# Column-tiled sums of a three-layer bias network: two groups at a time in every second group

## The edit

The sums of groups g - 2 and g - 1 are issued one after the other in groups with an even g, and none in groups with an odd g; the two last sums follow the last group. H2 has four buffers in place of two, so that a group's outputs stay until its sums are made.

```diff
-        H2 = [at(a, 2048).rearrange("p (i f) -> p i f", i=4) for a in (40976, 8192)]
+        H2 = [at(a, 2048).rearrange("p (i f) -> p i f", i=4) for a in (40976, 8192, 26384, 28432)]
...
-                    nc.scalar.activation(H2[g % 2][:, n, :], ps[:, bank(4 * g + n), :], ACT.Relu, bias=v("b1")).then_inc(s_h2_act, 1)
+                    nc.scalar.activation(H2[g % 4][:, n, :], ps[:, bank(4 * g + n), :], ACT.Relu, bias=v("b1")).then_inc(s_h2_act, 1)
...
-                    nc.vector.tensor_scalar(H2[g % 2][:, n, :], ps[:, bank(4 * g + n), :], v("b1"), 0.0, ALU.add, ALU.max).then_inc(s_h2_dve, 1)
+                    nc.vector.tensor_scalar(H2[g % 4][:, n, :], ps[:, bank(4 * g + n), :], v("b1"), 0.0, ALU.add, ALU.max).then_inc(s_h2_dve, 1)
...
                 for k in range(BKEYS):
-                    ins = mm(ps[32 * k:32 * k + 32, 7, :], SEL[:, g, :], H2[g % 2][:, k, :], start=(g == 0), stop=(g == GROUPS - 1))
+                    ins = mm(ps[32 * k:32 * k + 32, 7, :], SEL[:, g, :], H2[g % 4][:, k, :], start=(g == 0), stop=(g == GROUPS - 1))
...
                 if ahead:
                     first_layer(it, g + 1)
-                last_layer(it, g - 1)
+                if g % 2 == 0:
+                    last_layer(it, g - 2)
+                    last_layer(it, g - 1)
                 second_layer(it, g, 2)
                 second_layer(it, g, 3)
...
                 group(TURNS - 1, g, ahead=g < GROUPS - 1)
+            last_layer(TURNS - 1, GROUPS - 2)
             last_layer(TURNS - 1, GROUPS - 1)
```

## The program it belongs to

```python
pos = grid_q[None, :, None, :] - grid_kv[:, None, :, :]
bias = jnp.sign(pos) * jnp.log(jnp.abs(pos) + 1.0)
bias = jax.nn.relu(bias @ cpb_w0 + cpb_b0)      # 2 -> 128
bias = jax.nn.relu(bias @ cpb_w1 + cpb_b1)      # 128 -> 128
bias = bias @ cpb_w2 + cpb_b2                   # 128 -> 1
...
attn = jax.nn.softmax(sim + bias, axis=-1)
```

## Baseline

| | |
|---|---|
| median of the runs | 4982.69 us |
| profiled execution, its own time | 4977.72 us |
| span of its trace | 4975.9 us |
| TensorE busy | 4263.3 us (86%) |
| VectorE busy | 3605.8 us (72%) |
| ScalarE busy | 2698.0 us (54%) |
| 600 to 1200 us: TensorE, VectorE, ScalarE busy | 600.00, 511.67, 452.43 us |
| the same stretch: granted TensorE clock | 1.00 |

### One profiled run, no edit

The page is one execution under the profiler, slowest core; times in us unless marked ns, Lnnn a source line. Parts: engine busy times, 40 slices in busy tenths (PEclk is TensorE's granted clock), DMA queues, the critical chain, the costliest instruction groups (busy, mean ns, idle before and its releaser), DMA issues.

```text
span 4975.9 us, 69730 instructions
## 1 busy us (share of the span) xinstructions
PE 4263.3 (86%) x22656; PEld 2580.9 (52%) x22656; DVE 3605.8 (72%) x7728; ACT 2698.0 (54%) x3576; POOL 791.8 (16%) x381
## 2 busy tenths in 40 slices
PE   3899999999999999999769995789874777877773
PEld 2555555555555555555328873445432555655653
DVE  7688888888888888888533222334355999999997
ACT  1677777777777777777421122234321556555564
POOL 1122222222222222222020000000010212221122
PEclk7999999999999999999879996899987777787786
DMA  1000000000000000000120000000000000000000
GB/s 43 2 3 2 3 2 3 2 3 2 3 2 3 3 2 3 2 3 2 35 76 1 1 9 0 17 14 13 22 38 20 3 4 4 4 2 4 4 4 5
DMA packets 39950, 45.63 MB, mean 9 GB/s; under 512 B 20152, under 2 KB 29371, under 8 KB 38591
## 3 DMA queue, kind: packets, MB, share of 16 engines
q1 hardware_dynamic: 39152, 43.90, 2.9%
q10 hardware_dynamic: 720, 0.68, 0.0%
HBM read 35.76 MB, written 8.80 MB: 9 GB/s over the span
## 4 chain that ended last, share of the span: by engine, by line
PE 65%; issue 23%; DVE 5%; POOL 3%; ACT 3%; DMA 1%; DVEq 0%; ACTq 0%; SPq 0%; POOLq 0%
PE psum L1644 12%; PE psum L1655 10%; PE psum L1646 10%; PE psum L1645 9%; PE psum L1810 3%; PE psum L1630 3%; POOL late L700 3%; PE psum L1731 2%; PE psum L1730 2%; PE psum L1732 2%; PE psum L1843 2%; PE psum L1787 1%; PE psum L1724 1%; PE psum L1857 1%; DVE arena L1095 1%
## 5 line engine op out<-in xcount | busy, mean ns | idle before, releaser
L1150 DVE SCALAR_TENSOR_TENSOR h_parts<-psum,h_parts 128x1024 fp32r<-128x1024 f32 x1024 | 1206.4, 1220 | 345.5 <-ACT h_parts L758 345.5
L758 ACT ACTIVATE h_parts<-psum 128x1024 fp32r<-128x1024 f32 x1024 | 994.9, 1024 | 554.7 <-PE psum L1630 554.7
L1644 PE MATMUL psum<-h_parts,w_parts 128*128 128x512 f32 x2044 | 900.3, 440 | 2.5 <-DVE h_parts L1150 2.5
L1646 PE MATMUL psum<-h_parts,w_parts 128*128 128x512 f32 x2044 | 807.8, 395 | 0.0
L1645 PE MATMUL psum<-h_parts,w_parts 128*128 128x512 f32 x2044 | 800.1, 391 | 0.0
L659 POOL TENSOR_TENSOR arena<-arena 128x1024 bf16<-128x1024 bf16 x256 | 487.9, 1906 | 1872.6 <-PE psum L1630 1206.2
L1157 DVE TENSOR_SCALAR arena<-psum,vec 128x512 f32<-128x512 f32 x1024 | 740.5, 751 | 2.7 <-PE psum L1646 1.2
L764 ACT ACTIVATE arena<-psum,vec 128x512 f32<-128x512 f32 x1024 | 699.8, 692 | 5.8 <-PE psum L1646 2.7
L1644 PEld LDWEIGHTS psum<-h_parts,w_parts 128*128 128x128 f32 x2044 | 382.0, 187 | 612.0 <-issue 450.7
L1655 PE MATMUL psum<-arena 128*32 128x512 f32 x4096 | 545.5, 605 | 0.9 <-ACT arena L764 0.9
L1646 PEld LDWEIGHTS psum<-h_parts,w_parts 128*128 128x128 f32 x2044 | 383.7, 188 | 90.4
(11 more groups left out here) (293 smaller groups left out, 5445.2 us busy)
## 6 DMA issues: line engine op xcount, KB each, us to landing
arena<-feature_parts SPq DMA_DIRECT2D x512, 2.2 KB
arena<-in_mlp_w SPq DMA_DIRECT2D x2, 4096.0 KB, 15.2
arena<-in_qkv_a SPq DMA_DIRECT2D x8, 768.0 KB, 4.3
arena<-in_x SPq DMA_DIRECT2D x4, 1024.0 KB, 9.8
position_bias<-arena SPq DMA_DIRECT2D x256, 16.0 KB
arena<-position_bias SPq DMA_DIRECT2D x8, 512.0 KB, 3.5
arena<-in_f_q_w SPq DMA_DIRECT2D x1, 4096.0 KB
out_x<-arena SPq DMA_DIRECT2D x16, 256.0 KB, 2.3
```

The costliest lines, as they stand in the source:

```text
L758: nc.scalar.activation(h1[:, g % 2, 0, two, :], ps[:, two, :], ACT.Relu).then_inc(s_hi_done, 1)
L1150: nc.vector.scalar_tensor_tensor(h1[:, g % 2, 1, two, :], ps[:, two, :], 0.0, h1[:, g % 2, 0, two, :].bitcast(F32), ALU.max, ALU.subtract) ...
L1644: mm(z, w1p[:, 0, :], hi, start=True, stop=False)
L1646: mm(z, w1p[:, 1, :], hi, start=False, stop=True).then_inc(s_z2_done, 1)
```

## A guess before measuring

It took a 4.37 us three-engine loop to bound odd groups and TensorE even ones; 0.78 to 0.93 us over 256 pairs made 200 to 238 us more, with 5192 us predicted, range 5150 to 5232 us.

## Timing with the edit

Slower: a run takes 3.9% more time than it did.

The changed kernel takes 5178.36 us (median of 4 runs, 5172.94 to 5185.15), where the kernel before took 4984.58 us beside it: 193.8 us more, a ratio of 1.0389 with a 95% interval of 1.0374 to 1.0403. All of it lies in the bias network: from the first to the last start of a first layer (L1630) 2244.3 us passed before (147.0 to 2391.3) and 2438.4 us pass after (149.2 to 2587.6), 194.1 us more.

A forecast was written before the change was run, and what follows sets the result against it.

The forecast's parts named there:

- Loop and TensorE balanced to 0.07 us: Before the second layer: three-engine loop of 4.37 us and TensorE's own work nearly equal, a waiting matmul taking 0.30 against 0.23 us.
- The odd group keeps its period: Odd groups, losing 1.00 us of sums: TensorE runs out of work about a microsecond early, waits, period stays 4.37 us.
- The even group grows by the second set of sums, less the wait that goes: Even groups, TensorE the limit: 0.85 to 1.00 us of sums less 0.07 us of waiting, 0.78 to 0.93 us longer.
- The saved change of tiling gives nothing back: Odd groups: the saved change of tiling lies ahead of a wait, so it gains 0 us.
- The rival, that TensorE alone sets the period: Weight load's wait is slack; some 0.2 us per pair saved, about 4930 us; chance of faster by over 0.2%: 0.06.
- The buffers cost nothing: Second-layer output buffers: the extra ones cost no time, and ScalarE and VectorE do the same work.

## Looking back

### Why the prediction was right

**The main cause.** The kernel became 194 us slower because the sums were moved from groups that could not become shorter to groups that could only become longer. Each group's first layer on TensorE, its high parts on ScalarE (the relu, written as fp32r), its low parts on VectorE (the relu less the high part) and two tiles of its second layer on TensorE form a loop of 4.37 us; TensorE's own work filled that loop almost exactly. After the change an odd group still lasts 4.38 us, with TensorE idle for 0.80 us before the second layer, and an even group lasts 5.15 us. The measured proof: 0.69 us of useless matmuls added to each odd group left the time at 5179.12 us, while the same matmuls added to each even group took it to 5348.0 us, 169.6 us more than the 5178.36 us of the change; and cutting the parts on ScalarE and VectorE into smaller pieces, with TensorE's work unchanged, took it down to 5087.57 us.

**Loop and TensorE balanced to 0.07 us: held.** The prediction read this from two rows of the kernel before: a weight load released by VectorE's low parts, and a matmul of 0.30 us where its neighbour took 0.23 us. In that kernel TensorE was busy for 600.00 of the 600 us from 600 to 1200 us, and from 600 to 1800 us the chain that ended last ran along TensorE alone; by these TensorE would have been the only bound. The Trainium skill ("Trainium Kernel Development and Optimization", Performance Expectations) calls matmul busy time a bad metric for how close a kernel is to roofline, as matmuls are pipelined. This case agrees: with TensorE 100% busy, a wait for VectorE was already a bound of the period, as the odd group shows.

**The odd group keeps its period: held.** A period of 4.37 us was said, and 4.38 us measured. TensorE was to run out of work about a microsecond early; the wait of the weight load grew from 0.24 to 1.23 us, by 0.99 us.

**The even group grows by the second set of sums, less the wait that goes: held, at the lower end.** 0.85 to 1.00 us was taken for the second set, an estimate for which the prediction showed no row at its lower end; both sets take 1.85 us in the chain, so the second costs 0.85 us. With the 0.07 us of waiting that go, the group should last 4.37 + 0.85 - 0.07 = 5.15 us, which is what the timeline shows.

**The saved change of tiling gives nothing back: held.** The sums run in column tiles, the matmuls around them do not, and two sets made together need one change of tiling less. Two sets of sums apart take 2 x 1.00 us, together 1.85 us, so TensorE does save 0.15 us per pair of groups, 256 x 0.15 = 38 us in all. The Trainium skill ("TensorEngine Tiling (Array Packing)", Key Properties) says that changing the tiling mode drains TensorE; the 0.15 us agree with that, though no run here separates the change of tiling from other costs of a set. They turn up as waiting, since in the odd group TensorE waits for the low parts however soon it is free. The rival, that TensorE alone sets the period and the time falls to about 4930 us, needed that wait to be slack. It was a bound.

**The buffers cost nothing: held.** With four buffers alone the kernel took 4986.31 us, a ratio of 0.9994 (0.9985 to 1.0004).

**The size: 5192 us said, 5178.36 us measured.** The sum of the prediction was 200 to 238 us more, and 193.8 us was measured, just below it; the 5192 us, some 209 us more, lies in the lower half of that sum without a reason given, and it was the wider range, 5150 to 5232 us, that took in the measured time. Two terms make the difference. The even group's growth was taken as 0.78 to 0.93 us per pair, and it is 0.79 us by the trace (5.15 + 4.38 - 2 x 4.37); 256 x 0.79 = 202 us. The other term was left out: the kernel before lost something at the end of each turn. Where ScalarE takes the finished sums out of PSUM, its high parts follow each other after 4.49 us (1523.87 to 1528.36) in place of 4.37 us; taken for each of the 64 turns, the 0.12 us are 8 us. In the kernel after, a turn takes 38.1 us from one taking out to the next, four pairs of 9.53 us and no more. 202 - 8 = 194 us is what was measured. That the taking out is what costs the 0.12 us is read from its place in the trace; no run tested it.

**The step that failed was in an experiment.** With the parts cut into smaller pieces the next bound was to be the first layer's wait for the last low parts, and it was the second layer's wait for a PSUM bank that ScalarE frees late (the relu of tile 2, behind three pieces of high parts). The odd group took 4.04 us where 3.9 to 4.0 was expected, and the time, 5087.57 us where about 5088 us was expected, was met by another bound than the one it was worked out from.

### What to carry to other kernels

Where a loop over several engines and the work of the busiest engine take the same time, work moved from one round to the next makes one round longer and the other no shorter: batching to save a fixed cost (here 0.15 us), as far as this case shows, pays only if the round that loses the work has a loop that is shorter too. Look for the sign in the kernel before: a wait for another engine, however short (here 0.24 us of a weight load and 0.07 us of its matmul), in a stretch in which the busiest engine counts as 100% busy. And to find out whether a wait is a bound, put useless work into it: what costs nothing there and nearly its full price elsewhere (here 0.8 us against 169.6 us, for the same 177 us of matmuls) names the place where the time is free.

### What was not expected of the hardware

TensorE idle for 0.80 us in every 9.53 us kept its granted clock: 1.00, the level of 2.4 GHz, from 600 to 1200 us, with 549.52 us busy, as at 600.00 us busy before. Cutting one of VectorE's two writes of low parts per group, of 1024 columns, in two cost it little: 1225 ns for 128x1024 and 686 ns for 128x512, so 0.15 us more per group. That was cheap against the 0.34 us by which the odd group became shorter.
